# Scores of a small-head attention as float32 products of projections made in transposed form

## Chip, cores and metric

One Trainium2 chip, 8 cores. Every core runs the same program on its eighth of the batches and holds all the weights. The metric is the device time of one execution in microseconds, that of the slowest core; lower is better.

## What is computed

A decoder layer in pre-norm form on `x` (64 batches of 64 tokens, width 128, float32): self-attention with 16 heads of depth 8, a gated recurrence over the context, and a top-1 mixture of 8 experts. The change touches only how the attention scores come about:

```python
qkv = layernorm(x) @ w_qkv + b_qkv              # w_qkv: 128 x 384
q, k, v = heads(qkv)                            # 16 heads of depth 8
q, k = rope(q), rope(k)                         # the angle depends on the head alone, so it cancels in q k^T
scores = einsum('bhtd,bhsd->bhts', q, k) / sqrt(8)
x = x + softmax(scores) @ v @ w_fc + b_fc
x = x + recurrence(layernorm(x), ctx)           # r = 0.9 r + ctx*ctx over tokens; q * r
x = x + experts(layernorm(x))                   # hidden layer, logits, argmax, one of 8 experts
```

## The kernel before

A core has 512 tokens in four tiles of 128 (two batches of 64 tokens each, `t` = 0 to 3). The program is one block per engine; each block calls small stage functions in an order written out by hand, with a semaphore behind each result. PE, DVE, ACT and POOL each have such a list, and the four tiles overlap in it. So an instruction that waits holds up all that is behind it on its engine.

Attention for a tile `t`:

- DVE takes mean and variance (L391, L397), POOL the reciprocal root (L310, L313), DVE normalizes (`norm1`, L402). PE transposes the result (`xT_turn`, L913), ACT copies it to SBUF (`xT_copy`, L707).
- PE projects q and k with tokens in the rows (`project`, L924): 128x128 float32 products. The bias is a second matmul into the same sums: float32 `one_row` by `b_sb` for tiles 0 and 1 (L930), bfloat16 `ones_rows` by `b_rows` for tiles 2 and 3 (L935). `b_rows` is the bias split in three bfloat16 rows by four small POOL instructions (`bias_rows`, L246 to L253), ahead of the square of the context (`square_ctx`, L302, tile `kv`) in POOL's list.
- For float16 scores each of q and k is split in a high half (ACT, L716, tile `parts`) and a low half (DVE, L413), laid out so that a head fills 32 rows after the transpose. PE makes 8 float16 transposes (`qkT_turn`, L963), and ACT copies them out (L729, tile `qkT`).
- `scores` (L969) makes 32 products of 32 rows by 64 columns for the row maxima (two banks `ps_s`, and half way PE waits for its own first half). `scores_T` (L1003) makes the same 32 transposed, 16 into each bank `ps_e`. In both, two neighbouring products lie in different row groups and different column halves of the array.
- DVE takes the maxima (L443), PE transposes them (L1012) and subtracts them from the transposed scores (L1023), ACT exponentiates twice (L744 float32, L753 float16), POOL or DVE takes the rest (`EL`), and PE weighs V (L1037, L1039, L1052).
- V is a third projection (`project_v`, L948): four float32 products with 64 columns, 128 rows each, two in each column half, then a copy (L725) and a low half (L422, `v_low`). The next tile's `xT_turn` waits for `v_low`, which frees the bank.

`decay_sum` (L900) is one float32 product of 512 columns for the recurrence; it waits for `kv`, and in PE's list stands between `xT_turn(1)` and the projections of tile 1. `keep_warm` stages (L864) are products of zeros that fill PE. The rest is output projection, gate, experts and selection, each in its order per tile; DVE's list is the longest there.

Of the kernel before, what the change touches and what calls it, by code (L numbers as in the profile page):

```python
# [26 lines left out]
P = 128  # L27
T = 64
# [6 lines left out]
PARTS = 4  # L35
EPS = 1e-5
SCALE = float(DEPTH) ** -0.5
DECAY = 0.9
FCOL = DEPTH + 1
# [15 lines left out]
def decoder_layer(nc, x, ctx_in, w_qkv, b_qkv, w_fc, b_fc, w1, b1, w2, b2, ew, eb, early, late_consts, lower, shift, out):  # L55
# [5 lines left out]
    with ExitStack() as stack:  # L61
# [6 lines left out]
        def sem(name):  # L68
# [9 lines left out]
        id16 = sb("id16", [P, P], F16)  # L78
# [3 lines left out]
        one_row = sb("one_row", [P, P])  # L82
        still = sb("still", [P, WARM_COLS], F16)
        w_sb = sb("w_sb", [P, 3 * P])
        w_v = sb("w_v", [P, 2, T])
        b_sb = sb("b_sb", [P, 2 * P])
        b_above = sb("b_above", [BPARTS, 2, 2 * P], BF16)
        b_rest = sb("b_rest", [BPARTS, 2 * P])
        b_rows = sb("b_rows", [P, 2 * P], BF16)
# [32 lines left out]
        parts = sb("parts", [P, tiles, 2, HEADS, PARTS, DEPTH], F16)  # L122
        qkT = sb("qkT", [P, tiles, 2, QUADS, P], F16)
# [28 lines left out]
        ps_k16 = ps_k[:, :].bitcast(F16)  # L152
# [10 lines left out]
        names = ("pad_b pad_shift pad_mT pad_ffn pad_rows pad_eb one_zero eps still id16 ones v_zero v_ones w_v one b_above b_rest b_rows bv_ps b_out o_above o_rest o_rows b2_above b2_rest b2_rows eb_above eb_rest eb_rows eb_all kv rs_ps rs "  # L163
                 "st1 mv1 ve1 rstd1 xn1 xT_ps xT q_ps k_ps hi_q hi_k lo_q lo_k v_ps v_up v_down vl_up vl_down qkT_ps qkT "
# [8 lines left out]
        def v_views(h2, t):  # L173
            rows = slice(T * h2, T * h2 + T)
            src = ps_q[rows, 2 * P:3 * P].rearrange("p (b g d) -> p b g d", b=2, d=DEPTH)
            return src, [V[rows, t, part, :].rearrange("p (g b h f) -> p h b g f", b=2, h=2, f=FCOL)[
                :, h2, :, :, 0:DEPTH] for part in range(2)]

# [43 lines left out]
        def _(pool):  # L222
            g = nc.gpsimd

            def clear(_):

                g.memset(eps_sb[:, :], EPS).then_inc(S["eps"], 1)
                g.memset(half[:, :], -0.5).then_inc(S["eps"], 1)
                g.memset(one_row[:, :], 0.0).then_inc(S["one_zero"], 1)
                pool.wait_ge(S["one_zero"], 1)  # L230
                g.memset(one_row[0:1, :], 1.0).then_inc(S["one"], 1)
                g.memset(ones_rows[:, :], 1.0).then_inc(S["ones"], 1)
                g.memset(V[:, :, :, :].rearrange("p t a c -> p (t a c)").bitcast(F32), 0.0).then_inc(S["v_zero"], 1)
# [8 lines left out]

            def bias_rows(_):
                pool.wait_ge(b_in, 16)
                pool.wait_ge(lower_in, 16)
                take(g, b_sb[0:BPARTS, :], b_above, 0, BPARTS).then_inc(S["b_above"], 1)  # L246
                pool.wait_ge(S["b_above"], 1)
                g.tensor_tensor(b_rest[:, :], b_sb[0:BPARTS, :], b_above[:, 0, :], ALU.subtract).then_inc(S["b_rest"], 1)
                pool.wait_ge(S["b_rest"], 1)
                take(g, b_rest[:, :], b_above, 1, BPARTS).then_inc(S["b_above"], 1)  # L250
                pool.wait_ge(S["b_above"], 2)
                pool.wait_ge(S["pad_rows"], 3)
                g.tensor_tensor(b_rows[0:BPARTS, :], b_rest[:, :], b_above[:, 1, :], ALU.subtract).then_inc(S["b_rows"], 1)  # L253
# [80 lines left out]
            bias_rows(0)  # L334
            square_ctx(0)
            expert_bias(0)
            root1(3)
# [18 lines left out]
        def _(dve):  # L356
# [5 lines left out]
            def clear(_):  # L362

                v.memset(b_sb[:, :], 0.0).then_inc(S["pad_b"], 1)
# [5 lines left out]
                v.memset(b_rows[:, :].bitcast(F32), 0.0).then_inc(S["pad_rows"], 1)  # L370
# [7 lines left out]
            def out_bias(_):  # L378

                dve.wait_ge(S["bv_ps"], 1)  # L380
                dve.wait_ge(fc_in, 48)
                v.tensor_tensor(b_out[:, :], ps_c[0:BPARTS, 0:P], b_fc_sb[:, :], ALU.add).then_inc(S["b_out"], 1)

# [21 lines left out]
            def lo(qk, ps, hi_slots, lo_slots):  # L405
                name = "qk"[qk]

                def stage(t):

                    dve.wait_ge(S[f"hi_{name}"], t + 1)  # L410
                    mine = parts[:, t, qk, :, :, :]
                    src = ps.rearrange("p (h d) -> p h d", d=DEPTH).unsqueeze(2).to_broadcast([P, HEADS, 2, DEPTH])
                    v.tensor_tensor(mine[:, :, lo_slots, :], src, mine[:, :, hi_slots, :],  # L413
                                    ALU.subtract).then_inc(S[f"lo_{name}"], 1)
                return stage

            def v_low(t):

                for h2, name in ((0, "vl_up"), (1, "vl_down")):
                    dve.wait_ge(S["v_down"], t + 1)  # L420
                    src, (v_hi, v_lo) = v_views(h2, t)
# [139 lines left out]
            lo_q = lo(0, ps_q[:, P:2 * P], slice(0, 2), slice(2, 4))  # L561
            lo_k = lo(1, ps_k[:, 0:P], slice(0, 4, 2), slice(1, 4, 2))
# [10 lines left out]
            mean1(0)  # L573
            clear_eb(0)
# [6 lines left out]
            lo_q(0)  # L581
            lo_k(0)
            norm1(1)
            v_low(0)
            lo_q(1)
            out_bias(0)
            lo_k(1)
            max1(0)
            mean1(3)
# [3 lines left out]
            lo_k(2)  # L593
            lo_q(2)
# [9 lines left out]
            lo_k(3)  # L604
            lo_q(3)
# [80 lines left out]
        def _(act):  # L686
# [3 lines left out]
            def copies(_):  # L690
                act.wait_ge(early_in, 16)
                sc.copy(id16[:, :], ident).then_inc(S["id16"], 1)
# [12 lines left out]
            def xT_copy(t):  # L705
                act.wait_ge(S["xT_ps"], t + 1)
                sc.copy(xT[:, t, :], ps_q[:, 0:P]).then_inc(S["xT"], 1)  # L707

            def hi(qk, ps, slots):
                name = "qk"[qk]  # L710

                def stage(t):

                    act.wait_ge(S[f"{name}_ps"], t + 1)
                    src = ps.rearrange("p (h d) -> p h d", d=DEPTH).unsqueeze(2).to_broadcast([P, HEADS, 2, DEPTH])
                    sc.copy(parts[:, t, qk, :, slots, :], src).then_inc(S[f"hi_{name}"], 1)  # L716
                return stage
# [8 lines left out]

            def qkT_copy(t):
                act.wait_ge(S["qkT_ps"], t + 1)
                sc.copy(qkT[:, t, :, :, :].rearrange("p q g t -> p (q g t)"), ps_k16).then_inc(S["qkT"], 1)  # L729
# [51 lines left out]
            hi_q = hi(0, ps_q[:, P:2 * P], slice(0, 2))  # L781
            hi_k = hi(1, ps_k[:, 0:P], slice(0, 4, 2))
# [7 lines left out]
            copies(0)  # L790
            xT_copy(0)
            hi_q(0)
            copy_w_v(0)
            hi_k(0)
            v_copy(0)
            qkT_copy(0)
            xT_copy(1)
            hi_q(1)
            hi_k(1)
            v_copy(1)  # L800
            qkT_copy(1)
# [3 lines left out]
            hi_k(2)  # L805
            hi_q(2)
# [5 lines left out]
            v_copy(2)  # L812
            mT_copy0(1)
            qkT_copy(2)
# [5 lines left out]
            hi_k(3)  # L820
            hi_q(3)
# [4 lines left out]
            qkT_copy(3)  # L826
# [9 lines left out]
            v_copy(3)  # L836
# [17 lines left out]
        def _(pe):  # L854
# [51 lines left out]
            def xT_turn(t):  # L906
# [6 lines left out]
                nc.tensor.transpose(ps_q[:, 0:P], xn1[:, t, :], ident).then_inc(S["xT_ps"], 1)  # L913

            def project(qk, ps, name):
                def stage(t):
                    if t == 0:
                        pe.wait_ge(w_in, 16)
                    pe.wait_ge(S["xT"], t + 1)
                    if qk:  # L920
                        if t in (1, 2):
                            pe.wait_ge(S["qkT"], t)
                    cols = slice(P * qk, P * qk + P)
                    mm(ps, xT[:, t, :], w_sb[:, cols], start=True, stop=False)  # L924
                    if t < 2:

                        if t == 0:
                            pe.wait_ge(S["one"], 1)
                            pe.wait_ge(b_in, 16)
                        last = mm(ps, one_row[:, :], b_sb[:, cols], start=False, stop=True)  # L930
                    else:
                        if t == 2:
                            pe.wait_ge(S["ones"], 1)
                            pe.wait_ge(S["b_rows"], 1)
                        last = mm(ps, ones_rows[:, :], b_rows[:, cols], start=False, stop=True)  # L935
                    last.then_inc(S[name], 1)
                return stage

            def project_v(t):
# [3 lines left out]
                if t <= 1:  # L943
                    pe.wait_ge(S["lo_q"], t + 1)
                for b in range(2):
                    for h2 in range(2):
                        at = 2 * P + T * b
                        last = mm(ps_q[T * h2:T * h2 + T, at:at + T], xT[:, t, T * b:T * b + T], w_v[:, h2, :],  # L948
                                  start=True, stop=True)
                last.then_inc(S["v_ps"], 1)  # L950

            def qkT_turn(t):

                if t == 0:
                    pe.wait_ge(S["id16"], 1)
                if t >= 2:
                    pe.wait_ge(S["lo_q"], t + 1)
                pe.wait_ge(S["lo_k"], t + 1)
                for qk in range(2):
                    for g in range(QUADS):  # L960
# [322 lines left out]
```

## Time and profile before

| | us |
|---|---|
| median of 3 runs | 61.46 (61.09 to 61.63) |
| the profiled execution | 61.62 |
| span of its slowest core (core 3), first to last instruction | 59.8 |
| spans of the 8 cores | 56.7 to 59.8 |
| busy time PE, DVE, POOL, ACT on core 3 | 48.0, 39.2, 31.1, 28.1 |

Times in the rows are counted from the first instruction of core 3. A float32 matmul shows as two instructions in the profile (x2 for one product, x8 for four). The end of a matmul is modelled and includes its way through the array, so the step from one stage to the next is read from the starts.

### The profile page before, as it was taken

The numbers are of one execution on the slowest core, as the hardware profiler recorded it, in microseconds if no ns is written. First come the engines' busy times: TensorE is split into PE (matmuls) and PEld (weight loads), VectorE is DVE, ScalarE is ACT, GpSimd is POOL, SyncE is SP. The second block draws the span as 40 slices with busy tenths as digits, with TensorE's granted clock in tenths as the row PEclk, the third lists the DMA queues.
The fourth block names the chain that finished last, engine by engine and source line by source line (L and its number), as shares of the span: only waits on it lengthen the run. The fifth ranks groups of instructions, "written<-read, shape, count | busy, mean of one in ns | idle before, by whom it ended". The sixth has DMA issues, their size and how long they took to land.

```text
span 59.8 us, 1669 instructions; the slowest of 8 cores (56.7 to 59.8 us)
## 1 busy us (share of the span) xinstructions
PE 48.0 (80%) x624; PEld 33.7 (56%) x624; DVE 39.2 (66%) x137; ACT 28.1 (47%) x77; POOL 31.1 (52%) x63
## 2 busy tenths in 40 slices
PE   2999987209999999999998889989879995999000
PEld 2777765005778678676886567767274443555000
DVE  4765175000057839288982999898799778989940
ACT  2610167400043879977997836690131902950000
POOL 6960459898872200498169884405523556383000
PEclk9999999965555999999999999999999999999999
DMA  0624842056000000000000000000000000001102
GB/s 0 168 62 118 167 99 38 6 155 206 0 0 0 0 0 0 11 0 0 11 5 0 5 0 16 0 0 0 0 0 0 11 0 0 0 0 43 45 16 72
DMA packets 4014, 1.88 MB, mean 31 GB/s; under 512 B 768, under 2 KB 4006, under 8 KB 4006
## 3 DMA queue, kind: packets, MB, share of 16 engines
q1 hardware_dynamic: 3862, 1.71, 11.3%
q8 instruction: 5, 0.08, 0.6%
q10 hardware_dynamic: 144, 0.07, 0.4%
q14 instruction: 3, 0.02, 0.1%
HBM read 1.51 MB, written 0.26 MB: 30 GB/s over the span
## 4 chain that ended last, share of the span: by engine, by line
PE 26%; DVE 23%; POOL 16%; ACT 13%; issue 7%; SPq 5%; DMA 5%; POOLq 0%; DVEq 0%; ACTq 0%
DMA X<-in_x_dram 5%; DVE mine L518 5%; POOL rstd L313 4%; PE ps_d L900 3%; ACT ET L744 3%; ACT EH L753 3%; POOL b_above L186 3%; POOL EL L296 3%; DVE st L391 2%; DVE O L552 2%; ACT parts L716 2%; DVE xn L484 2%; POOL ve L310 2%; POOL kv L302 2%; PE ps_q L948 2%
## 5 line engine op out<-in xcount | busy, mean ns | idle before, releaser
L310 POOL TENSOR_TENSOR ve<-mv,eps_sb 128x1 f32<-128x1 f32 x12 | 2.9, 245 | 12.2 <-DVE mv L397 12.2
L864 PE MATMUL ps_d<-still 128*128 128x256 f16 x44 | 8.2, 344 | 1.1 <-DVE still L360 1.1
L296 POOL TENSOR_TENSOR EL<-ET,EH 128x512 f16<-128x512 f32 x3 | 3.9, 1293 | 6.7 <-ACT ET L744 4.9
L313 POOL TENSOR_TENSOR rstd<-ve,half 128x1 f32<-128x1 f32 x12 | 6.7, 561 | 0.9
L864 PEld LDWEIGHTS ps_d<-still 128*128 128x128 f16 x44 | 5.0, 123 | 2.6 <-DVE still L360 1.0
L413 DVE TENSOR_TENSOR parts<-ps_q,parts 128x256 f16<-128x256 f32 x4 | 1.7, 420 | 6.5 <-ACT parts L716 6.5
L443 DVE TENSOR_REDUCE mx<-ps_s 128x8 f32<-128x512 f32 x8 | 5.3, 688 | 0.2
L744 ACT ACTIVATE ET<-ps_e 128x512 f32<-128x512 f32 x8 | 4.9, 613 | 0.7 <-PE ps_e L1023 0.6
L753 ACT ACTIVATE EH<-ps_e 128x512 f16<-128x512 f32 x8 | 4.7, 606 | 0.3 <-PE ps_e L1023 0.3
L716 ACT CAST parts<-ps_q 128x256 f16<-128x256 f32 x4 | 1.5, 372 | 6.1 <-PE ps_q L930 6.1
L729 ACT COPY qkT<-ps_k 128x1024 f16<-128x1024 f16 x4 | 4.0, 1005 | 0.5 <-PE ps_k L963 0.4
L900 PE MATMUL ps_d<-kv,late_sb 128*128 128x512 f32 x2 | 2.1, 1138 | 2.6 <-POOL kv L302 2.6
L1096 PE MATMUL ps_s<-ew_sb,x3T 128*128 128x512 f32 x8 | 4.1, 592 | 0.0
L422 DVE TENSOR_TENSOR V<-ps_q,V 64x128 f16<-64x128 f32 x8 | 2.4, 301 | 2.2 <-ACT V L725 1.9
L1003 PE MATMUL ps_e<-qkT 32*64 32x64 f16 x128 | 3.5, 194 | 0.0
L969 PE MATMUL ps_s<-qkT 32*64 32x64 f16 x128 | 3.2, 207 | 0.1
L1003 PEld LDWEIGHTS ps_e<-qkT 32*64 32x64 f16 x128 | 2.6, 107 | 1.2 <-issue 0.7
L725 ACT CAST V<-ps_q 64x128 f16<-64x128 f32 x8 | 2.3, 284 | 1.9 <-PE ps_q L948 1.8
L1023 PE MATMUL ps_e<-mT,shift_sb 128*128 128x128 f16 x32 | 3.1, 219 | 0.0
L320 POOL TENSOR_TENSOR pairs<-late 128x256 f32<-128x256 f32 x3 | 2.2, 724 | 1.6 <-ACT late L778 1.4
L969 PEld LDWEIGHTS ps_s<-qkT 32*64 32x64 f16 x128 | 2.2, 115 | 1.3 <-issue 0.4
L707 ACT COPY xT<-ps_q 128x128 f32<-128x128 f32 x4 | 1.1, 265 | 3.9 <-PE ps_q L913 3.9
(145 smaller groups left out, 133.3 us busy)
## 6 DMA issues: line engine op xcount, KB each, us to landing
ew_sb<-in_L_ffn_expert_W_dram SPq DMA_DIRECT2D x1, 512.0 KB, 4.5
X<-in_x_dram SPq DMA_DIRECT2D x4, 64.0 KB, 2.8
C<-in_ctx_dram SPq DMA_DIRECT2D x1, 256.0 KB, 4.4
out_dram<-O SPq DMA_DIRECT2D x4, 64.0 KB, 1.6
w_sb<-in_L_attn_w_qkv_dram SPq DMA_DIRECT2D x1, 128.0 KB, 3.6
late_sb<-in_late_dram SPq DMA_DIRECT2D x1, 68.0 KB, 4.1
ident<-in_early_dram ACTq DMA_DIRECT2D x1, 64.0 KB, 2.2
w_sb<-in_L_attn_w_qkv_dram SPq DMA_DIRECT2D x1, 64.0 KB, 2.6
```

Source lines behind the costliest of these rows:

```text
L296: g.tensor_tensor(EL[:, t, jj, :, :], ET[:, t, jj, :, :], EH[:, t, jj, :, :], ALU.subtract).then_inc(S[f"low{jj}"], 1)
L310: g.tensor_tensor(ve[:, n - 1, t, :], mv[:, n - 1, t, 1:2], eps_sb[:, :], ALU.add).then_inc(S[f"ve{n}"], 1)
L313: g.tensor_tensor(rstd[:, n - 1, t, :], ve[:, n - 1, t, :], half[:, :], ALU.pow).then_inc(S[f"rstd{n}"], 1)
L443: v.tensor_reduce(mx[:, t, jj, :], ps_s[jj][:, :].rearrange("p (h s) -> p h s", s=T), AX_X, ALU.max).then_inc(S[f"mx{jj}"], 1)
L729: sc.copy(qkT[:, t, :, :, :].rearrange("p q g t -> p (q g t)"), ps_k16).then_inc(S["qkT"], 1)
L744: sc.activation(ET[:, t, jj, :, :].rearrange("p g t -> p (g t)"), ps_e[jj][:, :], ACT.Exp, scale=SCALE).then_inc(S[f"exp{jj}"], 1)
L753: sc.activation(EH[:, t, jj, :, :].rearrange("p g t -> p (g t)"), ps_e[jj][:, :], ACT.Exp, scale=SCALE).then_inc(S[f"high{jj}"], 1)
L864: mm(ps[:, 0:WARM_COLS], still[:, 0:P], still[:, :], start=True, stop=True)
L900: mm(ps_d[:, :], decay, kv[:, :, :].rearrange("p t d -> p (t d)"), start=True, stop=True).then_inc(S["rs_ps"], 1)
L969: return mm(ps[tok, at:at + T], qkT[rows, t, 0, g, tok], qkT[rows, t, 1, g, tok], stop=False, skip_group_check=True, **how)
L1003: last = mm(ps_e[jj][T * h2:T * h2 + T, at:at + T], qkT[rows, t, 1, g, tok], qkT[rows, t, 0, g, tok], start=(g == 0 and b == 0), stop=Fals ...
L1096: return mm(y, x3T[:, t, :], ew_sb[:, es, :].rearrange("p e n -> p (e n)"), start=False, stop=True)
```

## The change

q and k are projected with tokens in the columns, so nothing is transposed afterwards. The weights of k are reordered once (`by_group`) so that rows 32r to 32r+31 of `kT` hold four heads, 8 rows each. q is projected four times (`g` = 0 to 3), each time with a copy of the weights in which only head `g` of each group of four is kept and the rest is zero; a product over 32 rows then gives one head's scores. Both stay float32, so `parts`, `qkT`, `id16`, their copies and transposes go, and `scores` and `scores_T` become float32 products of the same 32x64 shape and number. The bias comes in by bfloat16 rows (`b_k`, and `b_q` in four masked copies) for all tiles; they are now made by DVE, between `mean1(0)` and `norm1(0)`. `root1(3)` moves ahead of `square_ctx` on POOL. k, xT and v share bank `ps_k`, q fills `ps_q`.

```diff
-            sp.wait_ge(S["pad_b"], 1)
-            sp.dma_start(b_sb[0:BPARTS, :], row(b_qkv[0:2 * P]).to_broadcast([BPARTS, 2 * P])).then_inc(b_in, 16)
+            sp.dma_start(b_sb[:, :], row(b_qkv[0:2 * P]).to_broadcast([BPARTS, 2 * P])).then_inc(b_in, 16)
+            sp.dma_start(lower_sb[:, :], lower).then_inc(lower_in, 16)
             sp.dma_start(X[:, 1, :], x_t[1]).then_inc(x_in[1], 16)
-            sp.dma_start(lower_sb[:, :], lower).then_inc(lower_in, 16)
...
+                v.memset(wq_all[:, :], 0.0).then_inc(S["pad_wq"], 1)
+                v.memset(bq_all[:, :].bitcast(F32), 0.0).then_inc(S["pad_rows"], 1)
+                v.memset(b_k[:, :].bitcast(F32), 0.0).then_inc(S["pad_rows"], 1)
...
+            def bias_top(_):
+                dve.wait_ge(b_in, 16)
+                dve.wait_ge(lower_in, 16)
+                take(v, b_sb[:, :], b_above, 0, BPARTS).then_inc(S["b_above"], 1)
...
             stats1(0)
             mean1(0)
+            bias_top(0)
+            bias_left(0)
+            bias_next(0)
+            bias_rows(0)
             clear_eb(0)
             norm1(0)
...
-            lo_q(0)
-            lo_k(0)
+            mean1(3)
             norm1(1)
             v_low(0)
...
+            def copy_w_q(_):
+                act.wait_ge(w_in, 16)
+                act.wait_ge(S["pad_wq"], 1)
+                sc.copy(masked(wq_all, slice(0, P)), by_mask(w_sb[:, 0:P])).then_inc(S["w_q"], 1)
+                sc.copy(by_group(w_k[:, :]), by_mask(w_sb[:, P:2 * P])).then_inc(S["w_k"], 1)
...
+            def qT_copy(t):
+                act.wait_ge(S["q_ps"], t + 1)
+                sc.copy(qT[:, t, :, :].rearrange("p g t -> p (g t)"), ps_q[:, :]).then_inc(S["qT"], 1)
+
+            def kT_copy(t):
+                act.wait_ge(S["k_ps"], t + 1)
+                act.wait_ge(S["v_ps"], t + 1)
+                sc.copy(kT[:, t, :], ps_k[:, P:2 * P]).then_inc(S["kT"], 1)
...
+            def project_k(t):
...
+                mm(ps_k[:, P:2 * P], w_k[:, :], xT[:, t, :], start=True, stop=False)
...
+                mm(ps_k[:, P:2 * P], b_k[:, :], ones_rows[:, :], start=False, stop=True).then_inc(S["k_ps"], 1)
+
+            def project_q(t):
...
+                for g in range(QUADS):
+                    mm(ps_q[:, P * g:P * g + P], w_q[:, g, :], xT[:, t, :], start=True, stop=False)
+                    last = mm(ps_q[:, P * g:P * g + P], b_q[:, g, :], ones_rows[:, :], start=False, stop=True)
+                last.then_inc(S["q_ps"], 1)
...
-                return mm(ps[tok, at:at + T], qkT[rows, t, 0, g, tok], qkT[rows, t, 1, g, tok], stop=False,
+                return mm(ps[tok, at:at + T], qT[rows, t, g, tok], kT[rows, t, tok], stop=False,
                           skip_group_check=True, **how)
...
-                                last = mm(ps_e[jj][T * h2:T * h2 + T, at:at + T], qkT[rows, t, 1, g, tok],
-                                          qkT[rows, t, 0, g, tok], start=(g == 0 and b == 0), stop=False,
+                                last = mm(ps_e[jj][T * h2:T * h2 + T, at:at + T], kT[rows, t, tok],
+                                          qT[rows, t, g, tok], start=(g == 0 and b == 0), stop=False,
                                           skip_group_check=True)
```

PE, tile 1 of the program before: the bias product of V, the transpose of tile 1, `decay_sum`, then the projections of q and k, the scores of tile 0 and the transposes of tile 1 (line, operation, output<-inputs, output rows x columns, count).

```order
L904 MATMUL ps_c<-wfc,bv_sb 3x128
L913 MATMUL ps_q<-ident,xn 128x128
L900 MATMUL ps_d<-kv,late_sb 128x512
L924 MATMUL ps_q<-w_sb,xT 128x128
L930 MATMUL ps_q<-b_sb,one_row 128x128
L924 MATMUL ps_k<-w_sb,xT 128x128
L930 MATMUL ps_k<-b_sb,one_row 128x128
L969 MATMUL ps_s<-qkT 64x64 x32
L948 MATMUL ps_q<-w_v,xT 64x64 x4
L963 MATMUL ps_k<-id,parts 128x128 x8
```

The same place now (`wq_all` is the masked q weights, `bq_all` their bias rows). Two rows of q and bias are shown; the pair stands four times.

```order
L894 MATMUL ps_c<-wfc,bv_sb 3x128
L904 MATMUL ps_k<-ident,xn 128x128
L890 MATMUL ps_d<-kv,late_sb 128x512
L910 MATMUL ps_k<-xT,w_k 128x128
L914 MATMUL ps_k<-ones_rows,b_k 128x128
L937 MATMUL ps_k<-w_v,xT 64x64 x4
L925 MATMUL ps_q<-xT,wq_all 128x128
L926 MATMUL ps_q<-ones_rows,bq_all 128x128
...
L944 MATMUL ps_s<-kT,qT 64x64 x32
```

The eight transposes are gone, V's projection has moved ahead of q's, and the scores of tile 0 stand behind four q projections of tile 1 instead of one.

POOL before, from the third root of the first norm to the square of the context:

```order
L310 TENSOR_TENSOR ve<-mv,eps_sb 128x1
L313 TENSOR_TENSOR rstd<-ve,half 128x1
L186 TENSOR_SCALAR b_above<-b_sb,lower_sb 3x256
L248 TENSOR_TENSOR b_rest<-b_sb,b_above 3x256
L186 TENSOR_SCALAR b_above<-b_rest,lower_sb 3x256
L253 TENSOR_TENSOR b_rows<-b_rest,b_above 3x256
L302 TENSOR_TENSOR kv<-C 128x512
```

POOL now, the same place:

```order
L306 TENSOR_TENSOR ve<-mv,eps_sb 128x1
L309 TENSOR_TENSOR rstd<-ve,half 128x1
L306 TENSOR_TENSOR ve<-mv,eps_sb 128x1
L309 TENSOR_TENSOR rstd<-ve,half 128x1
L298 TENSOR_TENSOR kv<-C 128x512
```

The four bias instructions have left POOL, and the root of tile 3 has come ahead of `kv`. On DVE the bias instructions stand now as follows, from the mean of tile 0 to its normalization:

```order
L413 BN_AGGR mv<-st 128x2
L198 TENSOR_SCALAR b_above<-b_sb,lower_sb 3x256
L387 TENSOR_TENSOR b_rest<-b_sb,b_above 3x256
L198 TENSOR_SCALAR b_above<-b_rest,lower_sb 3x256
L396 TENSOR_TENSOR bq_all<-b_rest,b_above 3x4x4x8
L398 TENSOR_TENSOR b_k<-b_rest,b_above 3x4x4x8
L372 MEMSET eb_all 128x512
L418 TENSOR_SCALAR xn<-X,mv,rstd 128x128
```

Before, only the clearing of `eb_all` stood between the two.

## Rows read from the trace of the kernel before

**Rows 1.** The page's busy times and its 40 slices, PE's row.

```profile
PE 48.0 (80%) x624; PEld 33.7 (56%) x624; DVE 39.2 (66%) x137; ACT 28.1 (47%) x77; POOL 31.1 (52%) x63
...
PE   2999987209999999999998889989879995999000
```

**Rows 2.** The chain that ended last, 8.9 to 16 us: start, us, what.

```profile
8.92 0.99 POOL b_above L186
...
12.40 1.01 POOL kv L302
...
13.45 2.07 PE ps_d L900 x2
15.53 0.43 PE ps_q L924 x2
```

**Rows 3.** Stages of core 3: window, its length, busy (instructions) of PE, PEld, DVE, ACT, POOL, PEclk.

```profile
15.30:39.70 24.40, 22.95 (x475) 18.21 (x474) 17.77 (x50) 17.61 (x46) 12.83 (x21) 0.92 0.01 3
39.70:59.80 20.10, 14.17 (x88) 8.15 (x85) 15.77 (x64) 5.89 (x21) 7.67 (x16) 1.00 0.05 14
```

**Rows 4.** Span and mean granted clock of the slowest and the fastest core.

```profile
core 3: 59.8 us, clock 0.943
...
core 6: 56.7 us, clock 0.991
```

**Rows 5.** The chain's PE pieces later on, one of each kind, not contiguous.

```profile
18.16 0.62 PE ps_q L948 x8
...
19.90 0.37 PE ps_e L1003 x16
...
35.56 0.22 PE ps_c L1063 x2
35.79 0.06 PE ps_c L1066
35.84 0.33 PE ps_d L864 x3
36.17 0.22 PE ps_e L1023 x4
...
37.37 0.38 PE ps_q L948 x8
```

**Rows 6.** PE timeline around tile 1's scores: start, us, instruction.

```profile
21.97 0.78 PE L969 MATMUL ps_s<-qkT 32*64 32x64 f16 x32
22.68 0.50 PE L864 MATMUL ps_c<-still 128*128 128x256 f16 x3
...
23.24 0.61 PE L963 MATMUL ps_k<-id,parts 128*128 128x128 f16 x8
23.69 0.27 PE L1012 MATMUL ps_s<-ident,mx 128*8 128x128 f32 x1
```

**Rows 7.** Timeline of SP's queue, DVE and PE in the first 7 us.

```profile
2.09 0.35 SPq L196 DMA_DIRECT2D X<-in_x_dram  x1
...
4.37 0.35 DVE L402 TENSOR_SCALAR xn<-X,mv,rstd 128x128 f32<-128x128 f32 x1 [0.50 <-POOL rstd L313]
5.27 0.29 DVE L391 BATCH_NORM_STATS2 st<-X 128x6 f32<-128x128 f32 x1 [0.55 <-DMA X<-in_x_dram]
...
6.10 0.27 PE L913 MATMUL ps_q<-ident,xn 128*128 128x128 f32 x1
```

**Rows 8.** Groups of instructions by shape: busy us, mean ns, idle before.

```profile
L413 DVE TENSOR_TENSOR parts<-ps_q,parts 128x256 f16<-128x256 f32 x4 | 1.7, 420 | 6.5 <-ACT parts L716 6.5
...
L703 ACT COPY rs<-ps_d 128x512 f32<-128x512 f32 x1 | 0.6, 594 | 0.0
...
L369 DVE MEMSET mT<- 128x512 f32 x1 | 0.5, 485 | 0.1
...
L382 DVE TENSOR_TENSOR b_out<-ps_c,b_fc_sb 3x128 f32<-3x128 f32 x1 | 0.3, 269 | 0.0
```

**Rows 9.** PE timeline, the transpose of the last tile's attention.

```profile
43.72 0.30 PE L1059 MATMUL ps_c<-ident,att 128*128 128x128 f32 x1 [0.62 <-DVE att L460]
```

More of the change, by code:

```diff
@@ L706, in xT_copy @@
                 act.wait_ge(S["xT_ps"], t + 1)
[L707 to L717, printed above, removed]
+                sc.copy(xT[:, t, :], ps_k[:, 0:P]).then_inc(S["xT"], 1)
+            def qT_copy(t):
[5 more added lines that the diff above has]
+                sc.copy(kT[:, t, :], ps_k[:, P:2 * P]).then_inc(S["kT"], 1)
             def v_copy(t):
@@ L788, in _ @@
             high1 = high(1)
-            copies(0)
+            copy_w_q(0)
+            copy_w_v(0)
             xT_copy(0)
-            hi_q(0)
-            copy_w_v(0)
-            hi_k(0)
+            kT_copy(0)
+            qT_copy(0)
             v_copy(0)
-            qkT_copy(0)
             xT_copy(1)
-            hi_q(1)
-            hi_k(1)
+            kT_copy(1)
+            qT_copy(1)
             v_copy(1)
-            qkT_copy(1)
             xT_copy(2)
@@ L804, in _ @@
             mT_copy1(0)
-            hi_k(2)
-            hi_q(2)
+            kT_copy(2)
+            qT_copy(2)
+            v_copy(2)
             high0(0)
@@ L912, in xT_turn @@
                     pe.wait_ge(S["vl_down"], t)
[L913 to L937, printed above, removed]
@@ new lines, in xT_turn @@
+                    pe.wait_ge(S["kT"], t)
+                nc.tensor.transpose(ps_k[:, 0:P], xn1[:, t, :], ident).then_inc(S["xT_ps"], 1)
+            def project_k(t):
+                if t == 0:
+                    pe.wait_ge(S["w_k"], 1)
+                pe.wait_ge(S["xT"], t + 1)
+                mm(ps_k[:, P:2 * P], w_k[:, :], xT[:, t, :], start=True, stop=False)
+                if t == 0:
+                    pe.wait_ge(S["ones"], 1)
+                    pe.wait_ge(S["b_k"], 1)
+                mm(ps_k[:, P:2 * P], b_k[:, :], ones_rows[:, :], start=False, stop=True).then_inc(S["k_ps"], 1)
@@ L947, in project_v @@
                         at = 2 * P + T * b
-                        last = mm(ps_q[T * h2:T * h2 + T, at:at + T], xT[:, t, T * b:T * b + T], w_v[:, h2, :],
+                        last = mm(ps_k[T * h2:T * h2 + T, at:at + T], xT[:, t, T * b:T * b + T], w_v[:, h2, :],
                                   start=True, stop=True)
                 last.then_inc(S["v_ps"], 1)
[L952 to L960, printed above, removed]
-                        at = P * (QUADS * qk + g)
-                        src = parts[:, t, qk, 4 * g:4 * g + 4, :, :].rearrange("p h a d -> p (h a d)")
-                        last = nc.tensor.transpose(ps_k16[:, at:at + P], src, id16[:, :])
-                last.then_inc(S["qkT_ps"], 1)
             def score_block(ps, jj, j, g, b, t, **how):
@@ L1101, in experts_a @@
                     if t == 0:
-                        pe.wait_ge(S["vl_down"], tiles)
+                        pe.wait_ge(S["qT"], tiles)
                 else:
@@ L1134, in _ @@
             warm_c(0)
+            project_k(0)
+            project_v(0)
             project_q(0)
-            project_k(0)
             warm_d(2)
-            project_v(0)
             warm_d(3)
-            qkT_turn(0)
             bias_v(0)
@@ L1143, in _ @@
             decay_sum(0)
+            project_k(1)
+            project_v(1)
             project_q(1)
-            project_k(1)
             scores(0)
-            project_v(1)
-            qkT_turn(1)
             warm_e(0)
@@ L1160, in _ @@
             subtract1(0)
-            qkT_turn(2)
             mT_turn0(1)
-            project_v(2)
             mT_turn1(1)
@@ L1180, in _ @@
             project_out(0)
-            qkT_turn(3)
             scores_T1(2)
```

119 lines of the change are left out of this document (50 added, 69 removed), and 1 row of the table names.

## The prediction

> **What bounds the kernel now.** I read the page's busy times first, then the chain, then the stages, then PE's timeline. PE is busy for 80% of the span, and its slices are full from the thirteenth on up to the experts [rows 1]. In the stage from 15.3 to 39.7 us PE is busy for 22.95 of 24.4 us, ACT and DVE for under 18 [rows 3]. This is the stage in which the change puts its work, and PE is what ends last there. After 39.7 DVE is the fuller one, 15.77 of 20.1 us. Ahead of 15.3 the chain goes another way: POOL makes bias rows from 8.92, then the square of the context until 13.41, and only then `decay_sum` may start on PE; it takes 2.07 us, since the granted clock is at its lower level there (float32 products of 128 columns take 0.43 us behind it, 0.22 later) [rows 2, 5]. The low level follows on the stretch in which PE waited for `kv`. Not every core has it: core 6 has a mean clock of 0.991 and is 3.1 us shorter than core 3 with 0.943 [rows 4].
>
> **The price of a float32 score product.** No row shows a float32 product of 32 rows by 64 columns. The nearest is V's projection: float32, 64 columns, neighbours in the two column halves. Four of these take 0.38 us at full clock, 0.62 at half [rows 5]. The difference, 0.24, is what streaming takes at full clock, so 0.060 a product, and 0.14 is fixed. The other way: a float32 product of 128 columns takes 0.22 [rows 5], so one of 64 takes 0.11 alone and 0.055 if two run side by side. I take 0.058. Bounds: 0.11 above (no two side by side); below, 0.023, what a float16 one takes (16 in 0.37, [rows 5]).
> The Trainium skill (TensorEngine Tiling, Restrictions and Gotchas, Gotcha 1) says that different row tiles cannot use the same PSUM bank at once, and every pair of score products is of two row tiles and one bank. By that rule 256 products of 0.11 would be due. The 16 float16 ones in 0.37 us speak against it: one after the other at 64 columns and 2.4 GHz they alone would take 0.43.
>
> **The change, part by part.** All prices at full clock.
> - `scores`, four times: now 0.71 (21.97 to 22.68, [rows 6]), which includes the wait for its own first half and the change of tile shape. Then 32 x 0.058 = 1.86, with 0.3 for that wait and shape: 2.15. Four times 1.44 = +5.7.
> - `scores_T`, eight times: now 0.37 [rows 5]. Then 16 x 0.058 + 0.15 = 1.08. Eight times 0.71 = +5.7.
> - Projections of tiles 1 to 3: k and q were two float32 products with a float32 bias (4 x 0.22 = 0.88, tile 1) or a bfloat16 bias (2 x (0.22 + 0.06) = 0.56, tiles 2 and 3). Now k once and q four times, 5 x 0.28 = 1.40. That is +0.5 and twice +0.85: +2.2 [rows 5].
> - The eight transposes go, 0.45 (23.24 to 23.69, [rows 6]), three times: -1.35. The fourth, of tile 0, is ahead of the stage.
> - ACT loses two splits and a 1024-column copy for each tile and gets a 512-column copy (0.59, as `rs`) and a 128-column one. DVE loses two subtractions of 0.42 for each tile [rows 8]. Neither bounds this stage. Their relief is worth something only through waits of PE that go: rows 3 leave 1.45 us idle in the stage, and as the modelled ends run some 0.16 beyond the next possible start (0.78 against 0.71, 0.61 against 0.45, [rows 6]), about a dozen waits hide 2 us more. I let all 3.5 go, since each producer has 1.4 to 2.8 us more per tile, and put 0.7 back: `xT_turn(2)` needs `v_low(1)`, which stands on DVE behind the maximum of tile 0 and so waits for the whole longer `scores(0)` (0.3), and the transposes of tile 1's maxima come right behind `scores(1)` with no `qkT_turn` between (0.4). Net -2.8. Behind each is queued all of PE's list. The bound is -0.75, if only what shows as idle goes.
>
> **The start.** The bias rows leave POOL, so `kv` no longer waits for them, but they are now on DVE ahead of `norm1(0)`, and need `lower`, whose transfer is now issued where X's second tile was. That one was issued at 2.09 and set DVE free at 5.27 [rows 7]. I take 5.0 for `lower` (bounds 4.2 to 5.3). Five small instructions of 0.27 (3x128) to 0.42 (128x256) [rows 8], with hand-overs some 2.0, then the clearing of `eb_all` (as `mT`, 0.49): `norm1(0)` starts at 7.4 and not at 4.37. Three more columns-full of zeros ahead of it (0.9 us, less 0.4 that go) end before X is needed but for 0.15. Before, PE turned tile 0 only at 6.10, behind the fillers [rows 7], so of these 3 us 1.4 were free: it turns now at 7.8. Then xT's copy, k, V (0.38), four q (1.1) until 10.1; ACT copies kT, qT (0.6), then V (0.6) until 11.5; `v_low(0)` until 12.15, and only then `xT_turn(1)`. POOL has meanwhile made all four roots and `kv` by about 11.7. So what is late next is `v_low(0)`. `decay_sum` at 12.3 takes 1.0 if the clock is high, and tile 1's projections start at 13.3, not 15.3: -2.0 (bounds -1.0 to -2.8). The waits of PE in this part are shorter, 1.4 us before `xT_turn(0)` and 1.2 before `xT_turn(1)`, with six filler products and the q projections between. So I expect the high clock to hold. Then the part of the stage that core 3 ran at half clock shrinks: four products from 0.43 to 0.22, V from 0.62 to 0.38, transposes and scores some 0.5 together: -1.6.
>
> **The tail.** From 39.7 on the work is the same, later. Before, the last tile's attention waited for DVE: PE stood idle 0.62 us for it [rows 9], behind V's low half of tile 3, which has moved well ahead. In the new order DVE is free when the last sums arrive: -0.9 (bounds 0 and -1.5).
>
> **Sum.** +5.7 +5.7 +2.2 -1.35 -2.8 -2.0 -1.6 -0.9 = +4.95. On the profiled execution (61.62, of which 59.8 are the span and 1.8 lie around it) this gives 66.6. That execution is 0.16 above the median, so against the median 66.4. A measurement here can tell about 1% from no change; this is 8%.
>
> **The rivals.**
> 1. *The products don't run side by side.* Then a score product costs 0.11, 256 x 0.052 = 13.3 more: 79.7 us. For it: the bank shared by two row tiles, and that a score product loads its weights into the same 32 rows in which its first half still streams. Against: the float16 pairs, and V's four products, which take 0.38 where serial ones would need 0.44 and their fixed part on top. The Trainium skill (TensorE: Matmul & The Clock Gate, Part 3, "The mechanism") has weight loads overlap only with matmuls in other row groups; by this V's products, all on the same four row groups, could not hide their loads either, and rows 5 show them at 0.060. Chance 0.08.
> 2. *Not slower: four score products at once.* `scores` and `scores_T` use all four row groups in turn. If the first pair of one half bank starts while the last pairs of the other stream, and the two instructions of a float32 product overlap as well, a product costs 0.029, and 256 x 0.029 = 7.4 us go: 59.0. It decides from 0.039 on (4.95 / 256 = 0.019 less than mine). For it: 32 float16 products in 0.71 [rows 6] are near what issuing allows, so streaming may not be their limit. Against: neighbouring pairs are on the same tile of the array, so they must follow each other. Chance 0.06.
> 3. *The clock falls all the same.* PE now stands idle twice for over a microsecond before 12.3. If the granted clock falls behind the second of these, the stage starts at half clock in the slowest core and `decay_sum` costs its 2.07 again: +1.0 and +1.6: 69.0. For it: core 3 of before. Against: core 6, and shorter waits. Chance 0.16.
>
> **How the numbers follow.** The likeliest case, PE bound with pairs side by side and the clock held, has 0.70; it gives 66.4, and with its own bounds (the start, the waits, a product at 0.055 to 0.065) 64 to 68.5. The range takes in rival 3 and a cheaper product (0.048): 63.5 to 70.5. Outside are rivals 1 and 2. Faster by over 1%: 0.05; within 1%: 0.03; slower by over 1%: 0.92.
>
> **What would show it.** In the new profile: the step from the start of 16 `scores_T` products to the next instruction at 1.08 (0.37 now; 1.9 by rival 1, 0.6 by rival 2); `scores` at 2.15; the start of tile 1's k projection at 13.3; `kv` ready before `xT_turn(1)`, with PE waiting there for `v_low(0)`; no idle time on PE in the stage but some tenths behind `scores(0)` and `scores(1)`; PE's busy time up by about 10 us, DVE's and ACT's down by 2 to 4 each; the granted clock at 1.0 from 12 to 20 us. The prediction is wrong if the stage from tile 1's projection to the first expert product lasts less than 29 or more than 36 us, or if something other than PE ends last in it.

## The result and the profile after

| | us |
|---|---|
| kernel before, median | 61.48 (61.09 to 61.63) |
| changed kernel, median | 70.41 (69.96 to 70.8) |
| ratio | 1.145, 95% interval 1.132 to 1.158 |
| profiled execution, and the span of its slowest core | 69.96, 68.2 |
| spans of the 8 cores | 66.5 to 68.2 |

In some executions one or more cores have a lower clock for long enough to lengthen the time; ratios leave these out, medians don't, and a kernel without a ratio had at most one other.

Slower, as forecast, but by 8.9 us where 4.9 were forecast. The time is just inside the range (63.5 to 70.5) and above the 64 to 68.5 of the case held likeliest. The page of the changed kernel, its busy times and PE's slices (of before: [rows 1]):

```profile
PE 58.0 (85%) x880; PEld 44.4 (65%) x880; DVE 38.2 (56%) x135; ACT 25.2 (37%) x74; POOL 27.5 (40%) x57
...
PE   3996399869999999899999799999996999699300
```

PE has 10 us more, ACT 2.9 and POOL 3.6 less, DVE only 1.0 less, for it has the bias and more clearing. The stages of core 3, from tile 1's projection to the first expert product and from there to the end (columns as in [rows 3]):

```profile
15.26:48.10 32.84, 32.05 (x732) 27.86 (x731) 15.76 (x42) 15.13 (x42) 10.24 (x18) 1.00 0.02 4
48.10:68.20 20.10, 14.12 (x87) 8.10 (x85) 15.71 (x64) 6.04 (x22) 7.68 (x16) 0.97 0.05 14
```

The stage has grown from 24.4 to 32.84 us, and is PE's alone: 0.79 us idle. The tail is the same to the hundredth, 20.10. And the stage begins at 15.26, as before (15.3), not earlier.

PE's timeline in it (start, us, instruction; one float32 product is x2):

```profile
17.49 1.72 PE L944 MATMUL ps_s<-kT,qT 32*64 32x64 f32 x64
19.14 0.50 PE L854 MATMUL ps_c<-still 128*128 128x256 f16 x3
19.57 1.15 PE L980 MATMUL ps_e<-qT,kT 32*64 32x64 f32 x32
20.65 0.27 PE L989 MATMUL ps_s<-ident,mx 128*8 128x128 f32 x1
...
22.26 0.39 PE L910 MATMUL ps_k<-xT,w_k 128*128 128x128 f32 x2
...
22.64 0.45 PE L937 MATMUL ps_k<-w_v,xT 128*64 128x64 f32 x8
23.02 0.49 PE L925 MATMUL ps_q<-xT,wq_all 128*128 128x128 f32 x2
...
24.39 0.39 PE L1000 MATMUL ps_e<-mT,shift_sb 128*128 128x128 f16 x4
```

A float32 product of q is followed by its bfloat16 bias product, not shown. From start to start: 16 products of `scores_T` take 1.08, 32 of `scores` 1.65 (against 0.37 and 0.71, [rows 5, 6]), k 0.38 and the four q 1.37.

Now the start, the chain of the changed kernel from 2 to 8 us:

```profile
2.10 3.08 DMA lower_sb<-in_lower_dram
...
5.28 0.35 DVE b_above L198
...
7.02 0.48 DVE eb_all L372
7.50 0.09 DVE xn L418
7.59 0.14 issue
7.73 0.30 PE ps_k L904
```

and the window 9.02 to 12.43 of core 3, in which tile 0's V and q are projected (same columns; PEclk 0.50):

```profile
9.02:12.43 3.41, 3.41 (x22) 2.98 (x23) 0.26 (x1) 0.33 (x2) 3.17 (x7) 0.50 0.16 21
```

So core 3 loses its clock here, 1.3 us behind a wait of 1.46 us for DVE, where before it lost it in the wait for `kv`. The length of the wait doesn't tell which core loses it: cores 1 and 2 waited 2.3 us at the same place and kept it. To compare without that, core 6, which has the full clock through the start and the stage in both kernels. Before:

```profile
0.00:13.09 13.09, 9.49 (x65) 6.69 (x66) 5.74 (x24) 4.63 (x11) 9.83 (x25) 1.00 0.45 113
13.09:36.60 23.51, 21.64 (x475) 16.97 (x474) 17.93 (x50) 17.67 (x46) 13.53 (x23) 1.00 0.02 5
36.60:56.70 20.10, 14.04 (x86) 8.12 (x85) 15.76 (x64) 5.88 (x21) 7.70 (x16) 0.97 0.05 14
```

Changed:

```profile
0.00:13.67 13.67, 10.39 (x65) 7.16 (x66) 6.85 (x30) 4.01 (x11) 8.13 (x23) 1.00 0.45 110
13.67:46.50 32.83, 32.04 (x732) 27.85 (x731) 15.76 (x42) 15.12 (x42) 11.67 (x18) 1.00 0.02 4
46.50:66.60 20.10, 14.02 (x85) 8.10 (x85) 15.72 (x64) 6.03 (x22) 7.68 (x16) 1.00 0.05 14
```

At full clock the change costs 0.6 at the start, 9.3 in the stage, nothing in the tail: 9.9 us. The slowest core was 3.1 us longer than core 6 before and is 1.6 longer now; that leaves the 8.4 between the spans 59.8 and 68.2.

Not all of the 3.1 was clock. On DVE of core 3, before, and on PE of core 6, before:

```profile
7.65 0.29 DVE L391 BATCH_NORM_STATS2 st<-X 128x6 f32<-128x128 f32 x1 [1.49 <-DMA X<-in_x_dram]
...
12.13 1.12 PE L900 MATMUL ps_d<-kv,late_sb 128*128 128x512 f32 x2 [1.64 <-POOL kv L302]
```

A tile of X landed late on core 3, and POOL's roots, bias rows and `kv` behind it: `decay_sum` starts 1.3 us later than on core 6 (13.45 [rows 2]). Only the other 1.8 are half clock, 0.9 in `decay_sum` (1.87 from start to start for 0.96) and 0.9 in the stage. Now the two cores turn tile 0 within 0.1 us of each other, and 1.5 of the 1.6 are half clock.

### The profile page after: what moved, and what is told of

Same layout as the page of the kernel before. It is cut to its first block, busy times and chain, and to the rows that moved or that the text cites. A ratio compares the mean times of both kernels' runs of the same rounds, so it can differ in the third digit from the quotient of the medians.

```text
span 68.2 us, 2189 instructions; the slowest of 8 cores (66.5 to 68.2 us)
## 1 busy us (share of the span) xinstructions
PE 58.0 (85%) x880; PEld 44.4 (65%) x880; DVE 38.2 (56%) x135; ACT 25.2 (37%) x74; POOL 27.5 (40%) x57
## 3 DMA queue, kind: packets, MB, share of 16 engines
q1 hardware_dynamic: 3862, 1.71, 10.2%
## 4 chain that ended last, share of the span: by engine, by line
PE 53%; DVE 24%; issue 6%; DMA 5%; POOL 4%; ACT 3%; SPq 2%; DVEq 0%
PE ps_e L980 10%; PE ps_s L944 9%; PE ps_q L925 9%; DMA lower_sb<-in_lower_dram 5%; DVE mine L523 4%; POOL rstd L309 3%; PE ps_k L937 3%; DVE mx L448 2%; PE ps_d L854 2%; DVE xn L489 2%; DVE O L557 2%; PE ps_c L854 2%; PE ps_k L910 2%; PE ps_q L926 2%; PE ps_e L1000 1%
## 5 line engine op out<-in xcount | busy, mean ns | idle before, releaser
L980 PE MATMUL ps_e<-qT,kT 32*64 32x64 f32 x256 | 9.2, 220 | 0.5 <-ACT EH L749 0.5
L980 PEld LDWEIGHTS ps_e<-qT,kT 32*64 32x64 f32 x256 | 8.1, 133 | 1.7 <-issue 1.3
L925 PE MATMUL ps_q<-xT,wq_all 128*128 128x128 f32 x32 | 7.2, 351 | 0.0
L944 PE MATMUL ps_s<-kT,qT 32*64 32x64 f32 x256 | 6.9, 223 | 0.0
L944 PEld LDWEIGHTS ps_s<-kT,qT 32*64 32x64 f32 x256 | 6.3, 132 | 0.6 <-issue 0.4
L925 PEld LDWEIGHTS ps_q<-xT,wq_all 128*128 128x128 f32 x32 | 5.8, 225 | 0.6
L427 DVE TENSOR_TENSOR V<-ps_k,V 64x128 f16<-64x128 f32 x8 | 2.4, 299 | 4.4 <-ACT V L725 4.2
L712 ACT COPY qT<-ps_q 128x512 f32<-128x512 f32 x4 | 2.3, 586 | 5.8 <-PE ps_q L926 5.8
L926 PE MATMUL ps_q<-ones_rows,bq_all 128*128 128x128 bf16 x16 | 3.9, 243 | 0.0
L471 DVE TENSOR_TENSOR x<-ps_c,X 128x128 f32<-128x128 f32 x4 | 1.2, 292 | 4.1 <-PE ps_c L1043 4.0
```

Source lines behind the costliest of these rows:

```text
L925: mm(ps_q[:, P * g:P * g + P], w_q[:, g, :], xT[:, t, :], start=True, stop=False)
L926: last = mm(ps_q[:, P * g:P * g + P], b_q[:, g, :], ones_rows[:, :], start=False, stop=True)
L944: return mm(ps[tok, at:at + T], qT[rows, t, g, tok], kT[rows, t, tok], stop=False, skip_group_check=True, **how)
L980: last = mm(ps_e[jj][T * h2:T * h2 + T, at:at + T], kT[rows, t, tok], qT[rows, t, g, tok], start=(g == 0 and b == 0), stop=False, skip_gro ...
```

## The experiments

Ratios are to the kernel before, run beside each.

**1. The products in float16 (x1).**

```diff
-        qT = sb("qT", [P, tiles, QUADS, P])
-        kT = sb("kT", [P, tiles, P])
+        qT = sb("qT", [P, tiles, QUADS, P], F16)
+        kT = sb("kT", [P, tiles, P], F16)
```

> The changed kernel with qT and kT stored as float16, so q and k are rounded to half precision; order and number of instructions as in the changed kernel. Theory A (PE's list bounds the stage; a float32 score product costs 0.058 us of it): scores falls from 1.65 to about 0.7, scores_T from 1.08 to 0.37, together -9.4 us of PE time, of which 1.5 to 3 come back as waits for ACT and DVE: 62 to 64 us against 70.4. Rival B (the extra time comes from the four q projections and from the waits on the new banks and copies, and the products are mostly hidden): 67 us or more.

Measured: 65.8 (65.08 to 67.25), above A's 62 to 64 and below B's 67, so this one didn't decide. In the profiled execution its cores spread from 60.1 to 64.0 us, since five of the eight ran 3.4 to 10.2 us of it at half clock. It was repeated from a better start (9, below).

**2. One q projection (x2).**

```diff
                 for g in range(QUADS):
-                    mm(ps_q[:, P * g:P * g + P], w_q[:, g, :], xT[:, t, :], start=True, stop=False)
-                    last = mm(..., b_q[:, g, :], ones_rows[:, :], start=False, stop=True)
+                    if g == 0:
+                        mm(ps_q[:, P * g:P * g + P], w_q[:, g, :], xT[:, t, :], start=True, stop=False)
+                    last = mm(..., b_q[:, g, :], ones_rows[:, :], start=g > 0, stop=True)
```

> The changed kernel without the float32 products of q for g = 1 to 3 (their bias products stay): 12 products of 128 columns left out, so three quarters of the heads have the bias alone as q. Theory A: each is 0.28 us on PE with nothing to hide it, 3 to 3.4 us in all: 67 us. Rival B: the projections only fill waits for kT and V copies, at most 1 us: 69.5 us or more.

Measured: 65.21, ratio 1.069 (1.051 to 1.086), 5.2 us less than the changed kernel. Core 6 gains 3.6 (66.6 to 63.0), A's 3.4 closely: twelve products, nothing hides them. The other 1.6 is the slowest core's: here all eight end between 63.0 and 63.2, and none has half clock in the start or the stage. That the edit brought this about is not shown, since PE waits up to 2.0 us ahead of `xT_turn(0)` here too. Rival B falls.

**3. Neighbours on one tile of the array (x5).**

```diff
-                    for g in range(QUADS):
-                        for b in range(2):
-                            for h2 in range(2):
+                    for h2 in range(2):
+                        for g in range(QUADS):
+                            for b in range(2):
```

> The changed kernel with the loops of scores_T turned, so that neighbouring products lie on the same tile of the array; all computed as before. Theory A (pairs in different column halves and row groups stream side by side, one after the other a product takes 0.11): scores_T goes from 1.08 to about 1.9, eight times 0.8 = 6.5 us: 77 us. Rival C (a product costs 0.058 whatever lies beside it, for the price is that of issuing two instructions and two weight loads): no change, 70.4.

Measured: 89.84 (88.53 to 91.42). Two things are in this number. Core 6 around 16 such products at full clock, and around 16 later (window, length, busy PE, PEld, DVE, ACT, POOL, PEclk):

```profile
17.76:19.59 1.83, 1.83 (x34) 1.76 (x33) 1.77 (x5) 0.00 (x0) 0.00 (x0) 1.00 0.00 0
...
41.67:44.91 3.24, 3.24 (x34) 3.12 (x34) 0.00 (x0) 1.81 (x5) 1.15 (x1) 0.50 0.00 0
```

1.83 against 1.08: side by side is what makes a product cost 0.058; alone it costs 0.11. Rival C falls. Core 7, never at half clock before 70.5, ends at 71.6, 5.1 later than in the changed kernel; eight times 0.75 are 6.0, and waits hid 0.9. What goes beyond that is the clock: seven of eight cores ran 14 to 38 us at half and end at 77.0 to 86.7. PE was busy throughout: on core 0 46.0 of the 46.0 us from 14 to 60, of which 37.5 were at half clock. The page's row of the granted clock for its slowest core:

```profile
PEclk9999999999555555555555555558999999999999
```

Theory A had the price right and said nothing of the clock, so its 77 was 13 short.

**4. Half banks interleaved (x6).**

```diff
-                for jj in range(HALVES):
-                    for g in range(QUADS):
-                        for b in range(2):
+                for g in range(QUADS):
+                    for jj in range(HALVES):
+                        for b in range(2):
                             last = score_block(ps_s[jj], jj, 2 * jj + b, g, b, t, start=(g == 0))
```

(and the second half likewise)

> The changed kernel with the two half banks of scores interleaved (jj inside g), so that four neighbouring products lie in four different row groups; all computed as before. Theory D (streaming limits, and four tiles of the array can stream at once; in the trace of the changed kernel scores takes 1.65 and not 2.15, as the second bank's products start while the first bank's run): scores goes to about 1.1, 2.2 us in all, 68.2. Rival E (issuing limits, at about 0.05 a product, or only two tiles run at once): no change or a loss of some tenths, for both maxima are then ready only at the end: 70.4 to 71.

Measured: 68.99, ratio 1.116 (1.081 to 1.152): unclear against 1.145. Its core 6 gains 0.4 (66.6 to 66.2); D forecast 2.2, E nothing. PE's timeline on core 6, scores of tile 0:

```profile
15.74 0.69 PE L944 MATMUL ps_s<-kT,qT 32*64 32x64 f32 x32
16.64 0.69 PE L944 MATMUL ps_s<-kT,qT 32*64 32x64 f32 x32 [0.20 <-PE ps_s L944]
17.26 0.50 PE L854 MATMUL ps_c<-still 128*128 128x256 f16 x3
```

16 float32 products now last 0.69 with the way out of the array, against 1.15 in `scores_T`: four tiles do stream at once, at about 0.03 a product (0.46 over 16 products is 0.029 less than the pairs' 0.058). But PE then waits until its first half has landed, which the second bank's products had covered: 1.52 for the whole instead of 1.65. Theory D is right on the mechanism and wrong on the gain.

**5 and 6. The start of the changed kernel (x3, x4).**

```diff
+            norm1(0)
             bias_top(0)
             bias_left(0)
             bias_next(0)
             bias_rows(0)
             clear_eb(0)
-            norm1(0)
```

> The changed kernel with norm1(0) ahead of the bias instructions on DVE; all computed as before. Theory F (the start is on the path; the wait for lower and the five bias instructions hold tile 0 back): xT_turn(0) at 6.3 and not 7.6 to 7.7, k(0) some 1.4 earlier, tile 1's projection about 1.3 earlier, limited then by kv at about 11.5; 69.1 against 70.4. Rival G (V's low half or kv sets tile 1's start anyway): under 0.4 us gained.

Measured: 67.46, ratio 1.105 (1.098 to 1.112), 2.9 less than the changed kernel; forecast 1.3 less. Every core is between 65.0 and 65.5, 1.1 to 1.6 less than the changed kernel's cores at full clock; the rest is that no core loses its clock at the start, in this and in the two like it (x4, x8). F holds, and G falls.

The second edit, ACT:

```diff
             kT_copy(0)
-            qT_copy(0)
             v_copy(0)
+            qT_copy(0)
```

> The former with V's copy of tile 0 ahead of q's on ACT as well. Theory F: V's low half is ready about 0.6 us earlier, but kv and the squares on POOL stand at 11.5 and now set the start: 0 to 0.3 us less than the former, 69.0. Rival H (v_low(0) was what set it, and kv is early): 0.6 to 0.9 less than the former, 68.3.

Measured: 66.99, ratio 1.101 (1.093 to 1.108), 0.5 less than the former, between F's 0.3 and H's 0.6; the intervals overlap. The trace shows the hand-over F named. In x3 PE waits 0.91 us ahead of `xT_turn(1)`; here, on core 6, it waits ahead of `decay_sum` instead, and for `kv`:

```profile
11.20 1.12 PE L890 MATMUL ps_d<-kv,late_sb 128*128 128x512 f32 x2 [0.77 <-POOL kv L298]
```

**7. The kernel before with its start mended (x7).**

```diff
-            bias_rows(0)
             square_ctx(0)
+            bias_rows(0)
```

> The kernel before, with square_ctx ahead of bias_rows on POOL and nothing else; all computed as before. Theory I (in the kernel before, PE's wait for kv and the half clock behind it cost what the prediction counted as gained, 2.0 and 1.6 us in the slowest core): kv ready at 10, decay_sum right behind xT_turn(1), tile 1's projection 1.5 to 2.5 earlier, no half clock from 12 on: 58.5 to 60 against 61.5. Rival J (the start is short of PE work anyway, so the half clock comes earlier or later all the same in the slowest of 8 cores): 60.5 or more.

Measured: 56.95 (56.68 to 57.15), ratio 0.934 (0.927 to 0.940). Timeline of POOL and PE on its core 1:

```profile
8.85 1.04 POOL L302 TENSOR_TENSOR kv<-C 128x512 f32<-128x512 f32 x1
9.87 0.93 POOL L186 TENSOR_SCALAR b_above<-b_sb,lower_sb 3x256 bf16<-3x256 f32 x1
...
10.84 1.08 PE L900 MATMUL ps_d<-kv,late_sb 128*128 128x512 f32 x2
11.76 0.38 PE L924 MATMUL ps_q<-w_sb,xT 128*128 128x128 f32 x2
```

`decay_sum` at 10.84, not 13.45, at full clock; tile 1's projection at 11.76, not 15.32. All cores are between 54.2 and 55.0, and none has half clock before the last 3 us. One exchange of two lines on POOL gains more than theory I's 1.5 to 3, beats both kernels, and rival J falls.

**8. All three edits on the changed kernel (x8).** The diffs of 4, 5 and 6 together.

> The changed kernel with three edits together: norm1(0) first, V's copy of tile 0 first, half banks of scores interleaved; all computed as before. If the gains add (1.4 from the start, four times 0.13 on scores as the trace of the interleaved kernel shows): 68.5 us. It stays slower than the kernel before by 6 us or more, as the float32 products and the q projections remain.

Measured: 66.86, ratio 1.096 (1.088 to 1.104), 1.6 below the forecast, which had left out that no core loses its clock at the start; the start's gain is there, and the interleaving's 0.1 over x4 can't be told from nothing.

**9. The better start with float16 products (x9).** The diffs of 1, 5 and 6 together.

> The changed kernel with the better start (norm1(0) and V's copy of tile 0 first) and qT and kT as float16, so q and k are rounded to half precision. By the steps of the traces the float32 products cost PE 0.94 a tile in scores and 1.42 in scores_T, 9.4 in all; against the 66.99 of the same start with float32. Theory A: a part comes back as waits, 58 to 60. If the half clock falls again in the middle of the stage, as it did in the first float16 kernel (6.8 us of it), up to 2 more.

Measured: 64.68 (63.11 to 66.01), above the forecast again. Core 6 alone kept the clock through the stage (span, mean clock):

```profile
core 6: 59.4 us, clock 1.000
core 7: 62.9 us, clock 0.902
```

Core 6 of x4 has 65.1. From tile 1's projection to the first expert product it takes 32.8 us there and 27.4 here, so at full clock float32 costs 5.4 us net in the stage (0.3 more lie ahead of it, where `kv` came earlier). PE's own steps say 9.4. The other 4.0 are waits that the long products hid. PE's idle time in the stage, 3.9 us here and 0.8 in x4, shows 3.1 of them; that the last 0.9 are short waits under the modelled ends is an estimate. The largest on x9's core 6 is this one:

```profile
30.74 0.44 PE L980 MATMUL ps_e<-qT,kT 32*64 32x64 f16 x16 [1.18 <-ACT EH L749]
```

Seven cores ran 6.8 to 10.2 us at half clock, from 23 us or later on, in the part of the stage that has waits of 0.2 us and more; with float32 pairs no core did there in any profiled execution.

**10. Interleaving in float16 (x10).** The diff of 4 on x7.

> The kernel before with square_ctx first and the half banks of its float16 scores interleaved; all computed as before. Theory D (four tiles stream at once, but a float16 product is then bound by issuing at about 0.02): scores gains at most 0.1, and the wait for the first half shows in full, as with float32: 56.7 to 57.3 against 56.95, no difference. Rival: streaming was the limit and 0.3 a tile goes: 55.8.

Measured: 57.17, ratio 0.935 (0.930 to 0.941): no difference, as D said; the step of `scores` on core 6 is 0.76 for 0.71. The rival's 55.8 is out.

**11. Serial products in float16 (x11).** The diff of 3 on x7.

> The kernel before with square_ctx first and the loops of scores_T turned, so that neighbours lie on the same tile of the array; all computed as before. Theory A (pairs side by side): a float16 product goes from 0.013 of streaming to 0.027, scores_T from 0.37 to 0.58, eight times 0.2 = 1.7 less what waits hide: 58 to 58.6. Theory K (narrow products one after the other let the granted clock fall although PE never waits, as in the serial float32 kernel): half clock in the stage on most cores, 2 us or more on top: 60 or more. Rival C (issuing is the price): 57.

Measured: 57.76 (57.74 to 57.83), ratio 0.947 (0.943 to 0.952), 0.8 more than x7: below A's 58 to 58.6 and above C's 57, so the step decides. The step of 16 on its core 6:

```profile
14.69 0.59 PE L1003 MATMUL ps_e<-qkT 32*64 32x64 f16 x16
15.21 0.27 PE L1012 MATMUL ps_s<-ident,mx 128*8 128x128 f32 x1
```

0.52 against 0.37: A's mechanism, at 0.15 for 0.2 a step, and part of it hidden. C falls. No core lost its clock in the stage, so theory K does not hold for float16.

## Why the prediction was right in direction and short in size

The bound and the stage were read rightly: PE ends last in the stage, and it lasts 32.84 us, within the 29 to 36 that were given for it. By terms, on core 3 (steps at full clock from core 6):

| term | forecast | measured |
|---|---|---|
| `scores`, four times | +5.7 | +3.8 (1.65 less 0.71) |
| `scores_T`, eight times | +5.7 | +5.7 (1.08 less 0.37) |
| projections, tiles 1 to 3 | +2.2 | +3.1 |
| transposes | -1.35 | -1.45 |
| waits of PE in the stage | -2.8 | -1.8, what is left of core 6's +9.3 |
| half clock gone from the stage | -1.6 | -0.9, core 3's 24.4 before less core 6's 23.5 |
| start of the stage | -2.0 | 0.0 |
| tail | -0.9 | 0.0 |
| sum | +4.95 | +8.4 |

- **The price of a float32 score product** was right: 0.058 from V's projection, and x5 gives the serial 0.11. Rival 1 is out by its own test. The Trainium skill (TensorEngine Tiling, Restrictions and Gotchas, Gotcha 1) says that different row tiles cannot use one PSUM bank at once. By that rule no pair could stream, and the trace does not agree: 1.08 for 16 products in pairs, 1.83 in x5. The Trainium skill (TensorE: Matmul & The Clock Gate, Part 3, "The mechanism") has weight loads overlap only with matmuls in other row groups. By that rule the serial products of x5, whose neighbours share a row group, would pay for their loads on top of streaming, and the trace does not agree either: they take 0.11 with their loads, half of a 128-column product's 0.22.
- **`scores`** was priced too high by 0.5 a tile. The prediction added the wait for the first half to the streaming. With long products the second bank's cover it. Where two banks meet, four tiles probably stream at once, which is argued from x6 and not read off here: rival 2's mechanism exists (x6), but only where neighbours lie on four row groups, and the list doesn't put them there.
- **Projections**: 0.28 for a float32 product and its bias was read from products behind one another. Alternating float32 and bfloat16 costs 0.33 each (four in 1.37), and a first float32 product more. The kernel before had such pairs already, 0.33 from start to start, in k and q of its tile 2:

```profile
20.99 0.44 PE L924 MATMUL ps_k<-w_sb,xT 128*128 128x128 f32 x2
...
21.32 0.44 PE L924 MATMUL ps_q<-w_sb,xT 128*128 128x128 f32 x2
```

- **Waits**: I let 3.5 us go and 0.7 come back. On core 6 PE's visible idle time in the stage fell from 1.87 to 0.79; what is left is 0.32 behind `scores(1)`, as forecast, and 0.47 for an exponential of ACT, which was not. What the relief of ACT and DVE is worth shows the other way round: with float16 products 4.0 of 9.4 us come back as waits (x9). They are hidden by the longer products, not saved.
- **The start is the step that failed**, 2.0 of the missing 3.4 us; the tail is 0.9, and the errors within the stage leave 0.6. That this is so little is luck: 1.9 too much for `scores` against 2.5 too little in the other terms. Its times were close at full clock: `norm1(0)` at 7.43 for 7.4, `xT_turn(0)` at 7.73 for 7.8, tile 1's projection at 13.67 on core 6 for 13.3. But the prediction took core 3's stall of before, with its late tile of X and its half clock, as the start of all, and gave the changed kernel the full clock. Half of the gain was the clock's (`decay_sum` at 1.0 for 2.07), and the slowest of eight cores lost it again, earlier. That is rival 3 (0.16) in kind and not as written: the clock fell behind the first wait and not the second, it was back for `decay_sum` and the stage, and it cost 1.5 us in V's and q's projections, not 1.0 and 1.6. Counted on core 6 the start is a loss of 0.6. x3 shows what it cost to have put the bias ahead of `norm1(0)`: 2.9 us, 1.1 to 1.6 of them at full clock. x7 shows that the stall by `kv` alone was worth 4.4 us in the kernel before, more than the 3.6 that the prediction gave it and its half clock.
- **The tail** was a misreading. V's projection and ACT's copy of tile 3 had moved ahead, but `v_low(3)` had not; it stands where it stood on DVE, 0.9 us ahead of the tail before (38.77) and 1.0 now. PE waits as before [rows 9], here in the changed kernel's timeline, DVE and PE:

```profile
47.12 0.63 DVE L427 TENSOR_TENSOR V<-ps_k,V 64x128 f16<-64x128 f32 x2
...
52.06 0.30 PE L1036 MATMUL ps_c<-ident,att 128*128 128x128 f32 x1 [0.62 <-DVE att L465]
```

- The order of the chain at the start was right (`kv` early, then `v_low(0)`), and x4 turned it over as expected. On POOL, DVE and PE of core 3:

```profile
10.44 1.04 POOL L298 TENSOR_TENSOR kv<-C 128x512 f32<-128x512 f32 x1
...
13.47 0.63 DVE L427 TENSOR_TENSOR V<-ps_k,V 64x128 f16<-64x128 f32 x2 [4.19 <-ACT V L725]
...
14.21 0.30 PE L904 MATMUL ps_k<-ident,xn 128*128 128x128 f32 x1 [0.80 <-issue]
```

What stays open: which of eight cores loses its clock at the start, since cores with longer waits kept it, and why the granted clock fell to its lower level for most of the stage in x5, with PE never idle, and not in x11. Both put narrow products one after the other; the float32 ones last longer. No run here separates the length of such a stretch from the number format.

## What to carry to other kernels

Price a new form of matmul by the nearest row that shares its width, its format and the position of its neighbours in the array, and take its step from start to start. Where PE bounds a stage, work given to PE is paid in full but for the waits that it hides (4.0 of 9.4 us here), and work taken from other engines buys no more than such waits. Compare the kernels on a core that kept its clock, then ask separately what the slowest of eight loses, and how much of that is clock and how much a transfer that landed late. A stall near the start cost its own length and a piece of half clock here, and exchanging the order of two stages on POOL was worth 4.4 us without touching the arithmetic.

## What was not expected of the hardware

- Four float32 products of 32x64 in four row groups stream at once: 16 in 0.69 us including the way out, against 1.15 for pairs and 1.83 from step to step for one after the other.
- The granted clock fell with PE fully busy: seven of eight cores, 14 to 38 us at half in x5, where neighbouring float32 products shared a tile. In the profiled executions of the kernels whose float32 score products lay in pairs, no core lost it from 15 us to the last tile's scores.
- With float16 in the same places, and waits of 0.2 to 1.2 us between, seven of eight cores lost it for 6.8 to 10.2 us (x9), though PE has less to do.
- Cores that waited 2.3 us for DVE ahead of `xT_turn(0)` kept the high clock, and one that waited 1.46 lost it, in the same execution of the changed kernel.
